# Keys-by-values in halves of 128 columns, a slot in another order: a gated-attention block on one Trainium2 core

## The chip, the cores and the metric

The kernel runs on one core of one Trainium2 chip. The metric is the device time of one execution in microseconds, lower being better. An execution has five engines at work: TensorE (matrix products, results in PSUM), VectorE, ScalarE, GpSimd, and SyncE, which only issues transfers.

## The reference

The input is 16 sequences of 256 tokens with 128 channels. A layer norm is followed by two branches whose results are added to the input:

```python
xn = layernorm(x)
# attention branch: a second norm, then
qk = silu(h @ Wqk.T + bqk);  v = silu(h @ Wv.T + bv)        # 32 and 256 wide
quad_q, lin_q, quad_k, lin_k = rope(qk * gamma + beta)      # four heads of 32
attn = relu(quad_q @ quad_k.T / 64 + bias) ** 2             # in groups of 64 tokens
quad_out = attn @ v
lin_kv = lin_k.T @ v / n                                    # per sequence: 32 x 256
lin_out = lin_q @ lin_kv
out = (silu(h @ Wg.T + bg) * (quad_out + lin_out)) @ Wo.T + bo   # and a norm over it
# feed-forward branch: xr, xk are mixes of xn with the token before
ffn = sigmoid(xr @ W_r.T) * (relu(xk @ W_k.T) ** 2 @ W_v.T)
```

## The kernel before

The 4096 tokens are worked on in eight units of 512 tokens (two sequences). A unit passes through all engines, and a *slot* `u` of the main loop is the time in which TensorE does unit `u`'s scores, attention, feed-forward and output, and unit `u + 1`'s transposes and projections. Each engine has its own program, an order written out by hand, and runs it strictly in that order; semaphores tie the programs together. A wait at the head of an engine's queue holds everything behind it.

TensorE's slot is: scores (line 991), transposes of the next unit (934), keys of the feed-forward (999), receptance (1009), query-key projection of the next unit (938 to 941), keys by values (1020), the quadratic part (1028), the linear part (1037), the next unit's rotary products (966) and gate projection (938 to 941), the second feed-forward product (1047), the output projection (1058) and the next unit's values (976 to 978). The float32 products are two instructions each.

Keys by values makes, for each of the two sequences, a 32x256 matrix in bank `p_kv`; it is made twice, into two neighbouring groups of 32 partitions, so that one evicting instruction of ScalarE (line 801) can write it to two groups of 32 partitions of `kvs` at once (the high part, rounded). VectorE writes the rest, what the rounding lost, to a third group (line 540, `low_kv`). The linear part contracts over these 96 rows with `lqs`, the queries as high part, low part (GpSimd, line 342) and, copied by a transfer that ScalarE's queue issues (740), the high part again.

The chain that feeds the next unit goes from the query-key projection to ScalarE's `silu_qk` (724, tile `s`), to GpSimd's `rotary_inputs` (331, tile `Z`), to TensorE's rotary product, whose bank `p_heads` is the same as `p_kv`. Behind `rotary_inputs` GpSimd takes `steps` (324), the difference of neighbouring tokens, from which VectorE's `mix` (517, 522) makes `xk` and `xr`. `gate` (551) multiplies attention's result by the gate; the output projection reads it. `rescale` (509) reads the bank of the transposed tokens, which is also that of the first half of the gate projection.

Of the kernel before, what the change touches and what calls it, by code (L numbers as in the profile page):

```python
# [45 lines left out]
def block_kernel(nc, x, weights, vectors, rows, consts, out):  # L46
# [8 lines left out]
    with ExitStack() as ctx:  # L55
# [134 lines left out]
        kv_done, kvh_ready, kv_ready = sem("kv_done"), sem("kvh_ready"), sem("kv_ready")  # L190
        lq_ready = sem("lq_ready")
# [22 lines left out]
        def _(sp):  # L214
# [60 lines left out]
        def _(pool):  # L275
# [123 lines left out]
            for u in range(units):  # L399
                if u + 2 < units:  # L400
                    rstds(u + 2)
                if u:
                    rstd3s(u - 1)
                    residuals(u)
# [6 lines left out]
                if u + 2 < units:  # L411
                    ratios(u + 2)
                if u:
                    squares(u)
                if u + 1 < units:
                    if u:
# [12 lines left out]
        def _(dve):  # L429
# [107 lines left out]
            def low_kv(u):  # L537
                for b in range(NB):
                    dve.wait_ge(kvh_ready, NB * u + b + 1)
                    dve.scalar_tensor_tensor(out=kvs[2 * QK:3 * QK, b, :],  # L540
                                             in0=p_kv[2 * b * QK:(2 * b + 1) * QK, 0:E],
                                             scalar=1.0 / SEQ, in1=kvs[0:QK, b, :].bitcast(F32),
                                             op0=ALU.mult, op1=ALU.subtract).then_inc(kv_ready, 1)

            def gate(u):
# [3 lines left out]
                for c in range(EC):  # L549
                    dve.wait_ge(att_done, EC * u + c + 1)  # L550
                    dve.tensor_tensor(gated[:, c, :], p_att[:, c, :], g[u % 2][:, c, :], ALU.mult  # L551
                                      ).then_inc(gated_ready, 1)
# [79 lines left out]
            normalize_mixed()  # L632
            flip_ratios(1)
            normalize(1)
            transposed_mixed()
            linear_keys(0, (0, 1, 2))
            mix(0)

            for u in range(units):
                if u == 0:  # L640
                    low_part(1)
                    linear_keys(0, (3,))
# [5 lines left out]
                else:  # L648
                    if u + 2 < units:
                        stats(u + 2)  # L650
                        variances(u + 2)
                    out_norm(u - 1)
                    linear_keys(u, (0, 1))
                    if u + 1 < units:
                        low_part(u + 1)
                    linear_keys(u, (2, 3))
                    if u + 1 < units:
                        rescale(u + 1)
                    output(u - 1)
                    low_kv(u)  # L660
                if u + 1 < units:
# [6 lines left out]
                    feed_forward(u)  # L668

            u = final  # L670
            dve.wait_ge(g_ready, EC * (u + 1))
            dve.wait_ge(o_done, u)
            dve.wait_ge(att_done, EC * (u + 1))
            for b in range(NB):
                at = slice(b * SEQ, (b + 1) * SEQ)
                for c in range(EC):
                    dve.tensor_tensor(gated[:, c, at], p_att[:, c, at], g[u % 2][:, c, at], ALU.mult
                                      ).then_inc(gated_ready, 1)
# [472 lines left out]
```

## Time and profile before

| | |
|---|---|
| median of 3 runs | 126.53 us (126.26 to 127.02) |
| the profiled execution: its own time, its span | 126.52 us, 124.7 us |
| busy share of the span: TensorE matmuls, VectorE, ScalarE, GpSimd | 93%, 79%, 74%, 67% |
| instructions | 2947 |
| granted TensorE clock | full speed in all 40 slices |

The span runs from the first to the last instruction of the program; the execution's own time holds 1.8 us more around it. A busy share is a mean over stages, so the rows below are from single stretches. A matmul's shown duration overlaps with that of its neighbours; the chain of waits shows what each adds. "PEld" is TensorE's weight loading.

### The profile page before, as it was taken

How to read it: one execution, taken by the hardware profiler on the slowest of the kernel's cores; microseconds unless marked ns; L12 is line 12 of the kernel's file. 1: busy time of each engine (PE TensorE's matmuls, PEld its weight loads, DVE VectorE, ACT ScalarE, POOL GpSimd, SP SyncE). 2: the span in 40 equal slices, each digit the busy share in tenths (PEclk: the TensorE clock that was granted, in tenths of full speed). 3: DMA queues.
4: the chain of work that ended last, by engine and by line, in shares of the span. 5: the costliest groups of instructions: out<-in, count | busy, mean ns of one | idle time of the engine just before them, and what ended most of it. 6: DMA issues, size and time to landing. Idle time of an engine off the chain costs nothing.

```text
span 124.7 us, 2947 instructions
## 1 busy us (share of the span) xinstructions
PE 116.5 (93%) x932; PEld 92.3 (74%) x932; DVE 97.9 (79%) x327; ACT 92.9 (74%) x193; POOL 83.7 (67%) x101
## 2 busy tenths in 40 slices
PE   6998949999999999999999999999999999999940
PEld 2465836799688977797689968897779768977930
DVE  0869699989967998879967996799884896587582
ACT  0647957699988798878889698879887883978140
POOL 5579358889793996489675969399648736566040
PEclk9999999999999999999999999999999999999999
DMA  3965330002330511124021502030113002101102
GB/s 105 294 121 160 116 105 8 0 21 58 113 92 1 143 47 33 56 74 118 0 84 30 165 0 87 6 105 3 50 39 80 25 0 84 26 0 34 50 0 87
DMA packets 12208, 8.18 MB, mean 66 GB/s; under 512 B 2081, under 2 KB 10786, under 8 KB 12194
## 3 DMA queue, kind: packets, MB, share of 16 engines
q1 hardware_dynamic: 10672, 6.80, 19.0%
q10 hardware_dynamic: 1522, 1.20, 3.9%
q8 instruction: 7, 0.11, 0.4%
q14 instruction: 7, 0.06, 0.1%
HBM read 5.36 MB, written 2.11 MB: 60 GB/s over the span
## 4 chain that ended last, share of the span: by engine, by line
PE 81%; DVE 2%; ACT 1%; issue 0%; DVEq 0%
PE ps L1028 13%; PE ps L1058 12%; PE ps L1020 6%; PE ps L999 6%; PE ps L1009 6%; PE ps L1047 5%; PE ps L966 5%; PE ps L941 4%; PE ps L939 4%; PE ps L938 4%; PE ps L991 3%; PE ps L1037 3%; PE ps L934 3%; PE ps L977 3%; PE ps L978 3%; PE ps L976 3%
## 5 line engine op out<-in xcount | busy, mean ns | idle before, releaser
L342 POOL TENSOR_TENSOR lqs<-qb,lqs 32x512 fp32r<-32x512 f32 x8 | 10.1, 1267 | 13.5 <-ACT lqs L736 11.9
L1028 PEld LDWEIGHTS ps<-a,v 128*128 128x128 f32 x128 | 14.9, 191 | 3.3 <-issue 3.3
L1028 PE MATMUL ps<-a,v 128*128 128x128 f32 x128 | 16.4, 281 | 0.0
L1058 PE MATMUL ps<-wo,gated 128*128 128x128 f32 x128 | 15.7, 276 | 0.1
L1058 PEld LDWEIGHTS ps<-wo,gated 128*128 128x128 f32 x128 | 14.9, 192 | 0.3 <-issue 0.3
L331 POOL TENSOR_TENSOR Z<-s,cst 64x512 f32<-64x512 f32 x7 | 8.8, 1264 | 7.7 <-ACT s L724 7.7
L551 DVE TENSOR_TENSOR gated<-ps,g 128x512 f32<-128x512 f32 x14 | 9.0, 686 | 6.0 <-PE ps L1037 6.0
L766 ACT ACTIVATE v<-ps 128x512 f32<-128x512 f32 x16 | 9.3, 592 | 5.2 <-PE ps L978 4.5
L294 POOL TENSOR_TENSOR rstd<-var,mhalf 128x8 f32<-128x8 f32 x7 | 12.0, 1717 | 1.6 <-DVE var L462 1.6
L938 PE MATMUL ps<-xhi,whi 128*128 128x512 f32 x24 | 12.9, 537 | 0.0
L1009 PEld LDWEIGHTS ps<-w,xr 128*128 128x128 f32 x64 | 8.4, 191 | 3.8 <-issue 3.7
L748 ACT ACTIVATE g<-ps,pbias 128x512 f32<-128x512 f32 x16 | 10.8, 675 | 0.5
L534 DVE STREAM_TRANSPOSE lk<-ps 32x128 f32<-32x128 f32 x32 | 10.2, 320 | 1.0
L351 POOL TENSOR_TENSOR xb<-X,row 128x512 f32<-128x512 f32 x8 | 10.3, 1281 | 0.0
L999 PE MATMUL ps<-xk,w 128*128 128x512 f32 x16 | 8.4, 604 | 1.7 <-DVE xk L517 1.7
L710 ACT ACTIVATE xa<-X,shift,rstd 128x128 f32<-128x128 f32 x24 | 9.8, 481 | 0.0
L976 PE MATMUL ps<-whi,xhi 128*128 128x256 f32 x32 | 9.6, 301 | 0.0
L324 POOL TENSOR_TENSOR step<-xnT 128x512 f32<-128x512 f32 x8 | 8.3, 1037 | 1.9 <-DVE xnT L489 1.9
L941 PE MATMUL ps<-xlo,whi 128*128 128x512 f32 x24 | 9.6, 399 | 0.0
L365 POOL TENSOR_TENSOR rest<-ffn,xb 128x512 f32<-128x512 f32 x7 | 9.0, 1282 | 0.8
L939 PE MATMUL ps<-xhi,wlo 128*128 128x512 f32 x24 | 9.4, 393 | 0.0
L732 ACT ACTIVATE kb<-ps 32x512 f32<-32x512 f32 x8 | 4.7, 591 | 6.2 <-PE ps L966 6.2
(108 smaller groups left out, 316.9 us busy)
## 6 DMA issues: line engine op xcount, KB each, us to landing
X<-in_x SPq DMA_DIRECT2D x7, 256.0 KB, 4.1
Q<-ratio_rows SPq DMA_DIRECT2D x7, 256.0 KB, 3.4
out_y<-Y SPq DMA_DIRECT2D x7, 256.0 KB, 2.2
lqs<-lqs ACTq DMA_DIRECT2D x8, 64.0 KB, 2.0
ratio_rows<-qT SPq DMA_DIRECT2D x28, 0.5 KB
w<-in_weights SPq DMA_DIRECT2D x1, 320.0 KB, 10.0
w<-in_weights SPq DMA_DIRECT2D x1, 288.0 KB, 3.7
row<-in_rows ACTq DMA_DIRECT2D x1, 192.0 KB, 5.8
```

The source lines that it names most:

```text
L294: pool.tensor_tensor(rstd[n % 2][:], var[n % 2][:], mhalf[:], ALU.pow).then_inc(rstd_ready, 1)
L351: pool.tensor_tensor(xb[:], X[u % NX][:], ln2b.unsqueeze(1).to_broadcast([P, NT, D]), ALU.add).then_inc(xb_ready, 1)
L534: dve.transpose(lk[q4 * BLOCK:(q4 + 1) * BLOCK, :, :], by_token[:, q4, :, :]).then_inc(lk_ready, 1)
L748: act.activation(g[n % 2][:, c, :], p_g[:, c, :], ACT.Silu, bias=pbias[:, c:c + 1]).then_inc(g_ready, 1)
L938: pe.matmul(dst, whi[:, at:at + P], xhi[:], start=True, stop=False)
L939: pe.matmul(dst, wlo[:, at:at + P], xhi[:], start=False, stop=False)
L941: return pe.matmul(dst, whi[:, at:at + P], xlo[:], start=False, stop=True)
L976: pe.matmul(dst, xhi[:, at], whi[:, wv], start=False, stop=False, skip_group_check=True)
L999: pe.matmul(p_k, w[:, W_K:W_K + D], xk[:].rearrange("p b n -> p (b n)"), start=True, stop=True).then_inc(k_done, 1)
L1009: last = pe.matmul(p_r[:, tile(t)], xr[:].rearrange("p b n -> p (b n)")[:, tile(t)], w[:, W_R:W_R + D], start=True, stop=True)
L1028: pe.matmul(p_att[:, c, tile(t)], v[:, t, c * P:(c + 1) * P], a2[:, t, :], start=(t == 0), stop=False, skip_group_check=True)
L1058: last = pe.matmul(bank[:, tile(t)], gated[:, c, tile(t)], wo[:, c, :], start=False, stop=(c == EC - 1), skip_group_check=True)
```

## The change

- `keys_by_values` makes each sequence's matrix once, in two halves of 128 columns, each in a partition group of its own; it stands ahead of the next unit's query-key projection, which the gate projection now follows directly. On TensorE `linear` stands behind `rotary_heads`.
- ScalarE evicts in four pieces of 32x128, and then copies the whole high part to the second group of `kvs`. `high_kv` goes ahead of `silu_qk`, `silu_gate` directly behind it, `sigmoid` behind that. The queries' high part (`high_queries`) and the transfer's issue move to the end of the slot.
- VectorE's `low_kv` has four pieces. `mix(u + 1)` goes ahead of `gate(u)`, which works by sequences in four pieces of 128x256, as the last slot already did; statistics are taken a slot earlier.
- The output projection starts when the first sequence is gated. GpSimd's order changes, and VectorE's ahead of the first slot.

```diff
@@ GpSimd
-            for u in range(units):
-                if u + 2 < units:
-                    rstds(u + 2)
-                if u:
-                    rstd3s(u - 1)
-                    residuals(u)
+            rstds(2)
+            shifts(2)
+            half_ratios(2)
+            ratios(2)
+            rests(0)
+            rstds(3)
+
+            for u in range(1, units):
+                rstd3s(u - 1)
+                low_queries(u, rstd3_ready, u)
                 if u + 2 < units:
                     shifts(u + 2)
                     half_ratios(u + 2)
-                if u and u + 1 < units:
+                    ratios(u + 2)
+                squares(u)
+                if u + 1 < units:
                     rotary_inputs(u + 1)
                     steps(u + 1)
...
+                if u + 3 < units:
+                    rstds(u + 3)
+                else:
+                    pool.wait_ge(mix_ready, 2 * min(u + 2, units))
+                residuals(u)
                 if u + 1 < units:
-                    if u:
-                        low_queries(u + 1, kact_ready, u + 1)
-                    else:
-                        low_queries(1, q_ready, 2)
                     rests(u)
@@ VectorE
             def low_kv(u):
                 for b in range(NB):
...
+                    for c in range(EC):
+                        at = slice((EC * b + c) * QK, (EC * b + c + 1) * QK)
+                        wide = slice(c * P, (c + 1) * P)
+                        dve.wait_ge(kvh_ready, EC * (NB * u + b) + c + 1)
+                        dve.scalar_tensor_tensor(out=kvs[2 * QK:3 * QK, b, wide], in0=p_kv[at, 0:P],
+                                                 scalar=1.0 / SEQ, in1=kvs[0:QK, b, wide].bitcast(F32),
+                                                 op0=ALU.mult, op1=ALU.subtract).then_inc(kv_ready, 1)
...
             normalize_mixed()
+            linear_keys(0, (0,))
+            transposed_mixed()
             flip_ratios(1)
             normalize(1)
-            transposed_mixed()
-            linear_keys(0, (0, 1, 2))
             mix(0)
...
                 if u == 0:
                     low_part(1)
-                    linear_keys(0, (3,))
+                    linear_keys(0, (1, 2, 3))
...
                 else:
-                    if u + 2 < units:
-                        stats(u + 2)
-                        variances(u + 2)
                     out_norm(u - 1)
-                    linear_keys(u, (0, 1))
+                    linear_keys(u, (0, 1, 2, 3))
                     if u + 1 < units:
                         low_part(u + 1)
-                    linear_keys(u, (2, 3))
-                    if u + 1 < units:
                         rescale(u + 1)
                     output(u - 1)
                     low_kv(u)
+                    if u + 2 < units:
+                        flip_ratios(u + 2)
+                    if u + 3 < units:
+                        stats(u + 3)
+                        variances(u + 3)
                 if u + 1 < units:
+                    mix(u + 1)
                     gate(u)
-                    if u and u + 2 < units:
-                        flip_ratios(u + 2)
-                    mix(u + 1)
@@ ScalarE
             def high_kv(u):
...
                 for b in range(NB):
-                    act.activation(kvs[0:2 * QK, b, :], p_kv[2 * b * QK:2 * (b + 1) * QK, 0:E],
-                                   ACT.Identity, scale=1.0 / SEQ).then_inc(kvh_ready, 1)
+                    for c in range(EC):
+                        at = slice((EC * b + c) * QK, (EC * b + c + 1) * QK)
+                        act.activation(kvs[0:QK, b, c * P:(c + 1) * P], p_kv[at, 0:P], ACT.Identity,
+                                       scale=1.0 / SEQ).then_inc(kvh_ready, 1)
+                act.wait_ge(kvh_ready, NB * EC * (u + 1))
+                act.activation(kvs[QK:2 * QK, :, :], kvs[0:QK, :, :].bitcast(F32), ACT.Identity
+                               ).then_inc(kv_copied, 1)
...
                 keys_relu(u)
-                sigmoid(u)
+                high_kv(u)
                 if u + 1 < units:
                     silu_qk(u + 1)
-                high_kv(u)
+                    silu_gate(u + 1)
+                sigmoid(u)
                 if u == 0:
                     centre_output()
+                output_bias(u, [p_o] if u < final else p_last)
                 if u and u + 2 < units:
                     normalize(u + 2)
-                output_bias(u, [p_o] if u < final else p_last)
                 if u + 1 < units:
                     move_heads(u + 1)
-                    silu_gate(u + 1)
                     value_biases(u + 1)
+                    high_queries(u + 1)
+                    copy_queries(u + 1)
@@ TensorE
                 for t in range(2):
                     for b in range(NB):
-                        for r in (2 * b, 2 * b + 1):
-                            last = pe.matmul(p_kv[r * QK:(r + 1) * QK, 0:E], lk[:, 2 * b + t, :],
-                                             v[:, 2 * b + t, :], start=(t == 0), stop=(t == 1))
+                        for c in range(EC):
+                            last = pe.matmul(p_kv[(EC * b + c) * QK:(EC * b + c + 1) * QK, 0:P],
+                                             lk[:, 2 * b + t, :], v[:, 2 * b + t, c * P:(c + 1) * P],
+                                             start=(t == 0), stop=(t == 1))
...
                 receptance(u)
+                keys_by_values(u)
                 if u + 1 < units:
                     project_qk(u + 1)
-                keys_by_values(u)
+                    project_gate(u + 1)
                 quadratic(u)
-                linear(u)
                 if u + 1 < units:
                     rotary_heads(u + 1)
-                    project_gate(u + 1)
+                linear(u)
                 mix_values(u)
                 project_output(u, [p_o] if u < final else p_last)
```

## Rows read from the trace of the kernel before

**Rows 1.** Engines' busy time in one slot: stretch, length, busy us and instructions by engine.
```profile
core 0: us, PE busy (x) PEld busy (x) DVE busy (x) ACT busy (x) POOL busy (x), PEclk, DMA share, GB/s
...
70.41:83.86 13.45, 13.45 (x115) 11.04 (x117) 11.39 (x40) 11.36 (x23) 10.13 (x12) 1.00 0.19 59
```

**Rows 2.** The chain of waits, a slot's start and a steady slot: start, us, what.
```profile
29.92 0.61 PE ps L991 x16
...
70.41 0.61 PE ps L991 x16
...
72.47 0.89 PE ps L1009 x8
...
74.06 1.00 PE ps L1020 x16
75.06 1.98 PE ps L1028 x16
...
77.52 0.86 PE ps L966 x2
...
79.77 0.89 PE ps L1047 x8
80.66 1.79 PE ps L1058 x16
82.44 0.12 PE ps L976
...
83.86 0.61 PE ps L991 x16
```

**Rows 3.** Timeline of ScalarE in that slot: start, us, line, output and input.
```profile
74.12 0.68 ACT L724 ACTIVATE s<-ps,pbias 64x512 f32<-64x512 f32 x1
75.13 0.78 ACT L801 ACTIVATE kvs<-ps 64x256 fp32r<-64x256 f32 x2 [0.33 <-PE ps L1020]
75.81 1.64 ACT L710 ACTIVATE xa<-X,shift,rstd 128x128 f32<-128x128 f32 x4
...
79.53 0.57 ACT L736 ACTIVATE lqs<-ps 32x512 fp32r<-32x512 f32 x1
...
80.13 0.52 ACTq L740 DMA_DIRECT2D lqs<-lqs  x1
```

**Rows 4.** Timeline of GpSimd in that slot.
```profile
74.88 1.26 POOL L331 TENSOR_TENSOR Z<-s,cst 64x512 f32<-64x512 f32 x1 [1.07 <-ACT s L724]
76.10 1.03 POOL L324 TENSOR_TENSOR step<-xnT 128x512 f32<-128x512 f32 x1
```

**Rows 5.** Timeline of VectorE in that slot.
```profile
78.75 0.71 DVE L517 SCALAR_TENSOR_TENSOR xk<-step,vec,xnT 128x512 f32<-128x512 f32 x1
79.38 0.75 DVE L522 SCALAR_TENSOR_TENSOR xr<-step,vec,xnT 128x512 f32<-128x512 f32 x1
```

**Rows 6.** The chain of waits in the last slot.
```profile
116.31 0.49 PE ps L1037 x4
...
116.93 0.77 DVE gated L677 x2
...
117.83 2.04 PE ps L1058 x16
```

**Rows 7.** Timeline of VectorE ahead of and in the first slot.
```profile
13.38 0.21 DVE L496 STREAM_TRANSPOSE qT<-q 128x32 f32<-128x32 f32 x1 [1.09 <-POOL q L317]
...
15.23 1.02 DVE L534 STREAM_TRANSPOSE lk<-ps 32x128 f32<-32x128 f32 x3
16.35 0.75 DVE L517 SCALAR_TENSOR_TENSOR xk<-step,vec,xnT 128x512 f32<-128x512 f32 x1
17.02 0.75 DVE L522 SCALAR_TENSOR_TENSOR xr<-step,vec,xnT 128x512 f32<-128x512 f32 x1
17.80 0.69 DVE L502 TENSOR_TENSOR xlo<-ps,xhi 128x512 fp32r<-128x512 f32 x1
...
20.33 0.69 DVE L509 TENSOR_TENSOR xnT<-ps,Q 128x512 f32<-128x512 f32 x1
```

**Rows 8.** Transfers: issue, KB each, us from issue to landing.
```profile
X<-in_x SPq DMA_DIRECT2D x7, 256.0 KB, 4.1
```

More of the change, by code:

```diff
@@ L261, in _ @@
                     store(u - 1)
-                if u + 2 < units:
+                if u == 0:
+                    store_ratio(2)
+                    spread_ratio(2)
+                if u and u + 2 < units:
                     store_ratio(u + 2)
@@ L548, in gate @@
                     dve.wait_ge(o_done, u)
[L549 to L552, printed above, removed]
+                dve.wait_ge(att_done, EC * (u + 1))
+                for b in range(NB):
+                    at = slice(b * SEQ, (b + 1) * SEQ)
+                    for c in range(EC):
+                        dve.tensor_tensor(gated[:, c, at], p_att[:, c, at], g[u % 2][:, c, at], ALU.mult
+                                          ).then_inc(gated_ready, 1)
             def feed_forward(u):
@@ L668, in _ @@
                     feed_forward(u)
+                    if u == 0:
+                        stats(3)
+                        variances(3)
             u = final
[L671 to L678, printed above, removed]
+            gate(u)
             feed_forward(u)
@@ L746, in silu_gate @@
                     if n >= 2:
-                        act.wait_ge(gated_ready, EC * (n - 1))
+                        act.wait_ge(gated_ready, NB * EC * (n - 1))
                     act.activation(g[n % 2][:, c, :], p_g[:, c, :], ACT.Silu, bias=pbias[:, c:c + 1]
                                    ).then_inc(g_ready, 1)
-                    if n and c == 0:
-                        copy_queries(n)
             def value_biases(n):
@@ L850, in _ @@
             move_heads(0)
+            high_queries(0)
             for u in range(units):
@@ L1018, in keys_by_values @@
                     for b in range(NB):
-                        for r in (2 * b, 2 * b + 1):
-                            last = pe.matmul(p_kv[r * QK:(r + 1) * QK, 0:E], lk[:, 2 * b + t, :],
-                                             v[:, 2 * b + t, :], start=(t == 0), stop=(t == 1))
+                        for c in range(EC):
+                            last = pe.matmul(p_kv[(EC * b + c) * QK:(EC * b + c + 1) * QK, 0:P],
+                                             lk[:, 2 * b + t, :], v[:, 2 * b + t, c * P:(c + 1) * P],
+                                             start=(t == 0), stop=(t == 1))
                 last.then_inc(kv_done, 1)
@@ L1052, in project_output @@
                 share = NT // len(banks)
-                for h, bank in enumerate(banks):
-                    pe.wait_ge(obias_ready, u + h + 1)
-                    pe.wait_ge(gated_ready, EC * (u + 1 + h))
-                    for t in range(h * share, (h + 1) * share):
-                        for c in range(EC):
-                            last = pe.matmul(bank[:, tile(t)], gated[:, c, tile(t)], wo[:, c, :],
-                                             start=False, stop=(c == EC - 1), skip_group_check=True)
-                    last.then_inc(o_done, 1)
+                for t in range(NT):
+                    h = t // share
+                    if t % share == 0:
+                        pe.wait_ge(obias_ready, u + h + 1)
+                    if t % HT == 0:
+                        pe.wait_ge(gated_ready, EC * (NB * u + t // HT + 1))
+                    for c in range(EC):
+                        last = pe.matmul(banks[h][:, tile(t)], gated[:, c, tile(t)], wo[:, c, :],
+                                         start=False, stop=(c == EC - 1), skip_group_check=True)
+                    if t % share == share - 1:
+                        last.then_inc(o_done, 1)
             warm_up()
```

19 lines of the change are left out of this document (6 added, 13 removed).

## The prediction

> **What bounds the kernel now.** I read the busy time of one steady slot first. In the slot from 70.41 to 83.86 us TensorE is busy for all 13.45 us, while VectorE (11.39), ScalarE (11.36) and GpSimd (10.13) have two to three us to spare [rows 1]. Then the chain of waits: from the first steady slot, which begins at 29.92, it runs through TensorE alone, one piece ending where the next begins, until the last slot [rows 2]. So each us taken from TensorE is a us gained, as long as nobody makes TensorE wait, and each wait on another engine that exceeds its present slack costs its whole excess. Then I read the timelines of ScalarE, GpSimd and VectorE in the same slot for the durations along the new order [rows 3, 4, 5], the chain of the last slot, where TensorE does wait for the gating [rows 6], VectorE's order in the first slot [rows 7], and the landing of the token loads [rows 8]. All positions below count from the start of a slot (70.41 in the rows).
>
> **What TensorE saves.** Eight keys-by-values products are 16 instructions of 256 columns, 1.00 us [rows 2]. An instruction of 128 columns takes 0.112 (16 in 1.79, line 1058), so one of 256 would take some 0.215, and 16 in 1.00 means four side by side: four rounds of 0.215 and 0.14 to get in and out. With 128 columns each the rounds are 0.112: 4 x 0.112 + 0.14 = 0.59, a saving of 0.41 a slot. Should something else set the round, the saving is 0; both ends are kept. The other matmuls are the same, so unhindered the slot would be 13.04, in the new order: receptance to 2.95, keys by values to 3.54, query-key projection (0.70) to 4.24, gate projection, quadratic, rotary and linear (2.25 for gate and rotary together, 1.98, 0.48) to 8.95, line 1047 (0.89) to 9.84, output projection (1.78) to 11.62, values (1.42) to 13.04.
>
> **What the new order makes the output projection wait for.** Two edits meet. Linear now ends at 8.95, and only 0.89 of other matmul work lies between it and the output projection; before, it was 3.14 (77.52 to 80.66). And on VectorE `mix(u + 1)` now stands ahead of `gate(u)`, so the gating also waits for `step`, which waits for GpSimd's rotary input, which waits for ScalarE's `silu_qk(u + 1)`, which now stands behind the whole of `high_kv(u)` with its copy. Step by step:
>
> - 3.54 keys by values end; ScalarE starts 0.07 later, as now (75.06 to 75.13): 3.61.
> - Four pieces of 32x128. The pair of 64x256 takes 0.78, 0.39 each, one after the other; 512 columns take 0.57 (line 736), so 256 columns more cost 0.18 and 128 fewer take off 0.09: 0.295 each, 1.18 for four [rows 3]. Ends: 1.56 if halving saves nothing; 0.82 if they overlap as the second of the pair does with its successor (75.81 is 0.68 behind 75.13, 0.10 before the pair's end): 0.18 apart and 0.28 for the last. I take 1.18, since both of the known pair and all of these read other partitions than the one before. To 4.79, and 0.03 (an estimate, under the 0.07 above, since no other engine takes part) for ScalarE to wait for its own results: 4.82.
> - The copy into the second 32 partitions, 32x512: 0.57 as line 736, and 0.02 to the next: `silu_qk` starts at 5.41 instead of 3.71 (74.12), and takes 0.68: 6.09.
> - GpSimd starts 0.08 later (74.80 to 74.88): 6.17. Rotary input to step 1.22, step 1.03 [rows 4]: 8.42.
> - VectorE: 0.05 (an estimate, a little under the 0.07 and 0.08 of the hand-overs above), `xk` 0.63 to `xr` [rows 5], `xr` to the gating 0.67 if it overlaps as `xk` does, 0.78 if not. In the first slot `xr` at 17.02 is followed only at 17.80 by an operation on PSUM that comes behind line 534 [rows 7]; the gating would likewise come behind a PSUM read from the upper partitions, line 540's last piece. I take 0.78: the gating starts at 9.88.
> - Two pieces of 128x256 (the first sequence) 0.77, then 2.17 until the 16 output matmuls have ended (117.70 to 119.87; 1.78 when they need not wait) [rows 6]: 10.65, 12.82. The second sequence's pieces follow at the same pace and are ahead of the matmuls that need them. Values 1.42: 14.24.
>
> The choice of 0.78 has a rule beside it. The Trainium skill, VectorE: DVE Perf Modes, section "Two Vector instructions with no wait between them", says that an instruction whose input starts in another group of 32 partitions than the last read of that memory is held until its predecessors are done; here that is 0.78, without it 0.67 and a slot of 14.13.
>
> So the slot becomes 14.24 instead of 13.45, **0.79 longer**, although TensorE has 0.41 less to do. By the low ends (0.82, 0.47 for an overlapped copy, 0.67) it is 13.65; by the high ends 14.6. Six slots (1 to 6) have this shape: +4.7, between +1.2 and +7.0.
>
> **First and last slot.** The last slot has no `mix` and no `silu_qk`; it keeps the 0.41. In the first, one key transpose instead of three precedes `mix(0)` (1.02 of transposes leave, [rows 7]) and the copy into `xnT` moves partly into VectorE's idle time ahead of 13.38: `xk` starts some 1.45 earlier than 16.35. But the gate projection now follows the query-key projection, and its bank must first be read by `rescale(1)`, which started at 20.33 and has two more transposes (0.70) between it and `xk`: 20.33 - 1.45 + 0.70 = 19.58, with 0.69 of its own 20.27. Gate, rotary, quadratic and linear from there 4.71 more, 24.98, then 0.13 + 0.77 + 2.17 + 1.42 as above: the second slot starts at 29.5 instead of 29.92. I take the 0.4 as gained, between 0 and 1.86 (1.45 + 0.41, if the rescaling were no hindrance).
>
> **Sum**, against the profiled execution's 126.52, which is the median of the runs (126.53) too: 126.52 - 0.4 + 4.7 - 0.4 = **130.4 us**.
>
> **Edits costed at nothing.** Transposing all four key quarters, the rescaling and `low_kv` in four pieces all lie in VectorE's time before 6; the statistics, variances and the ratio's flip come next and are covered by the wait for `step` (8.42). VectorE's slot grows by some 0.3 to 11.7 of 14.24; without the cover their excess would land on the gating. ScalarE gains 0.40 + 0.59 of work, and the queries' DMA (0.52 to issue) now stands behind a wait for ScalarE's own copy with `silu_values` behind it: 11.36 + 1.51 = 12.87 of 14.24, so its queue is full but not the bound; it would be only in a slot of 13.04. On GpSimd `residuals` moves behind `step` and `rstds`, so SP's load of X, which waits for it behind the two ratio transfers, leaves late in the slot; it lands 4.1 us after issue [rows 8], and its statistics are read only in the middle of the next slot. If it were late, `mix` would be late by as much. Rotary needs Z at 6.17 + 1.26 = 7.43, and TensorE comes to it at 7.62: 0.2 of slack, and anything beyond it is absorbed by the later wait.
>
> **The rivals.**
> 1. *ScalarE's small pieces overlap* (0.82 instead of 1.18, and 0.10 more at the copy's end). For it: the overlap behind 75.53; against it: none within the pair. Slot 13.76: 126.52 - 0.8 + 6 x 0.31 = 127.6. The Trainium skill, ScalarE: Activation LUTs, section "What ACT_TABLE_LOAD costs", gives such an overlap: "Back-to-back ACTIVATEs overlap by ≈ 93 ns"; by that the slot would be 13.85 (estimate). The pair in the trace does not show it.
> 2. *The gating is not late at all* (the other side). If `step` comes early enough, the gating starts 0.13 after linear (116.80 to 116.93), at 9.08, and the slot is 9.08 + 0.77 + 2.17 + 1.42 = 13.44, what it was. Then only first and last slot count: 126.52 - 0.8 - 0.1 = 125.6, faster. It decides when the gating is 0.79 earlier than my sum; even the low ends leave it at 9.29, so the prices of `Z` and `step` would have to fall as well. Between this and the low ends lie slots of 13.45 to 13.65, 126 to 127.1: no change.
> 3. *The rounds don't shorten*, the weight loads setting them: 0.41 more in all eight slots, 133.7. For it: 16 loads stand beside the 16 matmuls; against it: the 64-column scores do 16 instructions in 0.61 [rows 2].
>
> **Chances.** Forecast 0.55 (129.4 to 131.4), rival 1 0.17 (127.2 to 128.5), between rival 2 and the low ends 0.10, rival 2 itself 0.08, rival 3 0.10. A measurement of this kernel tells about 0.5% (0.6 us) from no change: faster 0.08, same 0.10, slower 0.82. The range runs from 126.2 to 132.0, leaving rivals 2 and 3 out.
>
> **What would show it.** Right: a slot of 14.2 with a gap of some 0.9 on TensorE ahead of the output projection in each, released by the gating; keys by values at 0.59; `silu_qk` starting 5.4 into the slot; VectorE idle ahead of `xk`, released by GpSimd's `step`. Wrong: TensorE without gaps and slots of 13.0; `silu_qk` before 4.5; the gating released by linear; or TensorE waiting for something not named here, such as the rescaling or the value biases.

## The result, and the profile after

The changed kernel takes 131.63 us (median of 4 runs, 131.22 to 132.04) where the kernel before took 126.78 beside it on the same chip (126.26 to 127.08): a ratio of 1.037 with an interval of 1.032 to 1.042, so it is slower. The profiled execution took 131.22, its span 129.3; before, 126.52 and 124.7.

The six steady slots went from 13.45 us to 14.29 (slot 1 from 13.58 to 14.38), which is 4.98 in all. What lies behind the start of the last slot went from 14.03 to 13.51, a gain of 0.52; only 0.15 of it lies ahead of the output projection, which starts 6.98 into that slot instead of 7.13, and 0.37 lies behind SyncE's issue of the last stores (2.89 to the end of the span instead of 3.26), which the change does not touch. The second slot starts 0.11 later than before. 4.98 - 0.52 + 0.11 = 4.57 of span, and 4.6 is what the two spans differ by.

The busy time of the steady slot that answers to [rows 1] (TensorE, its weight loads, VectorE, ScalarE, GpSimd):

```profile
core 0: us, PE busy (x) PEld busy (x) DVE busy (x) ACT busy (x) POOL busy (x), PEclk, DMA share, GB/s
72.99:87.28 14.29, 13.52 (x116) 11.32 (x117) 12.86 (x44) 12.38 (x26) 10.25 (x11) 1.00 0.14 44
```

TensorE is no longer busy all the time: 0.77 of the slot is a gap, at full clock. Where it lies is seen in TensorE's timeline of this slot (start, us, line, output and input; in brackets the idle time ahead and what ended it):

```profile
72.92 0.69 PE L1004 MATMUL ps<-qb,kb 128*64 128x64 f32 x16
...
75.88 0.64 PE L1034 MATMUL ps<-v,lk 128*32 128x128 f32 x16
...
78.65 1.95 PE L1043 MATMUL ps<-a,v 128*128 128x128 f32 x16
80.60 1.10 PE L979 MATMUL ps<-Z,heads 128*128 128x512 f32 x2
81.13 1.04 PE L1053 MATMUL ps<-lqs,kvs 96*128 96x256 f32 x4
82.01 1.05 PE L1063 MATMUL ps<-wf,kact 128*128 128x128 f32 x8
83.83 2.02 PE L1076 MATMUL ps<-wo,gated 128*128 128x128 f32 x16 [0.77 <-DVE gated L562]
...
87.21 0.69 PE L1004 MATMUL ps<-qb,kb 128*64 128x64 f32 x16
```

A shown duration overlaps with the next one, so the starts tell what the slot loses against the 13.04 that the prediction gives TensorE alone. The output projection starts 1.82 behind line 1063, where 0.88 is enough (79.61 to 80.49 in the kernel before): 0.94. The rotary product starts 1.95 behind the quadratic part, where 1.78 is enough (in the runs below in which it does not wait), and linear follows it after 0.53 instead of 0.46: 0.24. The values start 1.78 behind the output projection instead of 1.71. That is 1.25 in all, the whole of 14.29 - 13.04.

Linear (line 1053) now runs only one group ahead of the output projection (1076), and the output projection waits for the gating. The output projection's wait stands in seven slots, 0 to 6, 5.4 us in all. Positions below count from 72.99, since the chain of waits puts a slot's start 0.07 later than this timeline. The other engines in the same slot, ScalarE first (compare [rows 3]):

```profile
76.59 1.15 ACT L808 ACTIVATE kvs<-ps 32x128 fp32r<-32x128 f32 x4 [0.40 <-PE ps L1034]
77.77 0.63 ACT L811 ACTIVATE kvs<-kvs 32x512 fp32r<-32x512 f32 x1
78.43 0.68 ACT L729 ACTIVATE s<-ps,pbias 64x512 f32<-64x512 f32 x1
```

GpSimd ([rows 4]):

```profile
79.19 1.26 POOL L335 TENSOR_TENSOR Z<-s,cst 64x512 f32<-64x512 f32 x1 [1.88 <-ACT s L729]
80.41 1.04 POOL L328 TENSOR_TENSOR step<-xnT 128x512 f32<-128x512 f32 x1
```

VectorE ([rows 5]):

```profile
80.46 1.01 DVE L474 TENSOR_SCALAR minus<-mv 128x4 f32<-128x4 f32 x1
81.48 0.75 DVE L524 SCALAR_TENSOR_TENSOR xk<-step,vec,xnT 128x512 f32<-128x512 f32 x1
82.15 0.74 DVE L529 SCALAR_TENSOR_TENSOR xr<-step,vec,xnT 128x512 f32<-128x512 f32 x1
82.93 1.42 DVE L562 TENSOR_TENSOR gated<-ps,g 128x256 f32<-128x256 f32 x4
```

Read as one staircase: keys by values, four pieces and a copy on ScalarE, `silu_qk`, `Z`, `step`, `xk`, `xr`, gating, output projection. The chain of waits names its end, in slot 6:

```profile
107.76 0.08 POOL Z L335
...
108.98 1.05 POOL step L328
...
110.06 0.75 DVE xk L524
...
111.84 0.43 DVE gated L562
...
112.41 2.02 PE ps L1076 x16
...
118.42 0.57 PE ps L1034 x16
...
121.02 0.71 PE ps L1053 x4
121.73 0.99 PE ps L1063 x8
...
122.77 2.04 PE ps L1076 x16
```

The last rows, from 118.42, answer to [rows 2, 6]: keys by values is 0.57 instead of 1.00, and in the last slot, which has no `mix`, the output projection starts 0.05 after its predecessor. Of the 0.43 saved there only 0.15 is left at the output projection: linear starts 2.10 behind the quadratic part instead of 1.81, just behind the end of ScalarE's copy at 120.87.

```profile
120.24 0.63 ACT L811 ACTIVATE kvs<-kvs 32x512 fp32r<-32x512 f32 x1
```

### The profile page after: what moved, and what is told of

Read it like the earlier page. It is cut to its first block and busy times, and to the rows that moved or that the text cites. A ratio compares the mean times of both kernels' runs of the same rounds, so it can differ in the third digit from the quotient of the medians.

```text
span 129.3 us, 3011 instructions
## 1 busy us (share of the span) xinstructions
PE 116.5 (90%) x932; PEld 94.0 (73%) x932; DVE 106.4 (82%) x357; ACT 100.6 (78%) x217; POOL 84.1 (65%) x101
## 5 line engine op out<-in xcount | busy, mean ns | idle before, releaser
L335 POOL TENSOR_TENSOR Z<-s,cst 64x512 f32<-64x512 f32 x7 | 8.9, 1265 | 13.3 <-ACT s L729 13.3
L1043 PE MATMUL ps<-a,v 128*128 128x128 f32 x128 | 15.7, 276 | 0.0
L562 DVE TENSOR_TENSOR gated<-ps,g 128x256 f32<-128x256 f32 x32 | 11.3, 417 | 1.5 <-PE ps L1053 1.3
L808 ACT ACTIVATE kvs<-ps 32x128 fp32r<-32x128 f32 x32 | 8.6, 269 | 4.5 <-PE ps L1034 3.9
L376 POOL TENSOR_TENSOR rstd<-var,mhalf 128x4 f32<-128x4 f32 x7 | 7.1, 1021 | 7.0 <-DVE var L583 7.0
L576 DVE BATCH_NORM_STATS2 st<-ps 128x6 f32<-128x128 f32 x28 | 6.2, 285 | 5.7 <-PE ps L1076 5.7
L951 PE MATMUL ps<-xhi,whi 128*128 128x512 f32 x24 | 10.4, 432 | 0.0
L524 DVE SCALAR_TENSOR_TENSOR xk<-step,vec,xnT 128x512 f32<-128x512 f32 x8 | 6.0, 749 | 5.3 <-POOL step L328 5.2
L762 ACT ACTIVATE ps<-row 128x512 f32<-128x512 f32 x16 | 9.0, 592 | 1.7 <-DVE gated L562 1.5
L550 DVE SCALAR_TENSOR_TENSOR kvs<-ps,kvs 32x128 fp32r<-32x128 f32 x32 | 9.2, 288 | 1.2 <-ACT kvs L808 0.2
L755 ACT ACTIVATE g<-ps,pbias 128x512 f32<-128x512 f32 x16 | 10.0, 672 | 0.0
```

The costliest lines, as they stand in the source:

```text
L755: act.activation(g[n % 2][:, c, :], p_g[:, c, :], ACT.Silu, bias=pbias[:, c:c + 1]).then_inc(g_ready, 1)
L951: pe.matmul(dst, whi[:, at:at + P], xhi[:], start=True, stop=False)
L1043: pe.matmul(p_att[:, c, tile(t)], v[:, t, c * P:(c + 1) * P], a2[:, t, :], start=(t == 0), stop=False, skip_group_check=True)
```

## The experiments

All compute the full reference. Positions count from a slot's start. The kernel before ran beside each of them, at 126.73 to 127.35 us; a ratio is to the kernel before beside it.

The theory: in the changed kernel the slot is set by the staircase above. The rivals: linear itself, too close to the output projection; or VectorE, ScalarE or the rounds of TensorE.

**The copy behind `silu_qk`** takes one step out of the staircase and nothing else.

```diff
-                high_kv(u)            # pieces and copy
+                high_kv(u)            # pieces
                 if u + 1 < units:
                     silu_qk(u + 1)
+                copy_kv(u)
+                if u + 1 < units:
                     silu_gate(u + 1)
```

> The changed kernel with one edit: the copy of the high part goes behind silu_qk instead of ahead of it. Theory (a chain from the evictions to the output projection, each us of it a us of the slot): silu_qk starts 0.66 us earlier (0.63 of the copy and its wait), the slot falls by 0.66 to 13.63, the time by 6 x 0.66 to about 127.7 us. Rival (the gating or TensorE's order sets the slot, ScalarE's order does not matter): slot 14.29, time 131.6.

Measured: 127.54 us, ratio 1.0049 (1.0011 to 1.0087), slots of 13.66: 0.63 less for the copy of 0.63, and TensorE's wait is 0.39 instead of 0.77:

```profile
81.98 2.02 PE L1080 MATMUL ps<-wo,gated 128*128 128x128 f32 x16 [0.39 <-DVE gated L562]
```

What leaves ScalarE's order ahead of `silu_qk` leaves the slot. The wait fell by only 0.38. The other 0.25 lies at the rotary product, which in the changed kernel waits for `Z`: it starts 1.95 after the quadratic part there and 1.78 here, and linear follows it after 0.53 there and 0.46 here, so that TensorE reaches line 1063 at 8.84 instead of 9.09 behind its first scores.

**Linear ahead of rotary**, in the changed kernel, so that linear's results come earlier:

```diff
                 quadratic(u)
+                linear(u)
                 if u + 1 < units:
                     rotary_heads(u + 1)
-                linear(u)
```

> The changed kernel with one edit: on TensorE linear stands ahead of rotary again. Theory (the gating waits for the mix, not for linear): the gating starts where it did, 9.94 us into the slot; slot 14.29, time 131.6 us. Rival (linear is too close to the output projection): linear ends 0.86 earlier, and the slot falls by 0.4 to 0.86, the time to 126.5 to 129.

Measured: 131.62 us, ratio 1.0348 (1.0293 to 1.0403), slots of 14.28. TensorE arrives earlier at the output projection and waits there by that much longer:

```profile
84.26 2.02 PE L1076 MATMUL ps<-wo,gated 128*128 128x128 f32 x16 [1.01 <-DVE gated L562]
```

Linear's place doesn't set the slot of the changed kernel.

**Gating ahead of `mix`** takes the gating out of the staircase.

```diff
                 if u + 1 < units:
-                    mix(u + 1)
                     gate(u)
+                    mix(u + 1)
```

> The changed kernel with one edit: the gating stands ahead of the mix again. Theory (the gating waits for silu_qk, rotary input, step and mix): the gating starts 0.13 us after the linear part, some 9.1 us into the slot instead of 9.94, so the slot falls from 14.29 to 13.44 and the time by 6 x 0.85 to about 126.5 us. Rival (ScalarE's five evictions or the halves themselves cost the time): slot stays at 14.29, time at 131.6. Rival (linear behind rotary is what is late): slot 13.9 or more, since the gating cannot start before linear ends.

Measured: 130.59 us without one run of 285.86, which the comparison leaves out; ratio 1.0272 (1.0214 to 1.0331), steady slots of 13.93 to 14.01, and 15.03 in slot 1. The size missed, and the timelines of VectorE and GpSimd show why:

```profile
81.67 1.42 DVE L562 TENSOR_TENSOR gated<-ps,g 128x256 f32<-128x256 f32 x4 [0.69 <-PE ps L1053]
83.00 1.41 DVE L524 SCALAR_TENSOR_TENSOR xk<-step,vec,xnT 128x512 f32<-128x512 f32 x1
```

```profile
82.59 1.27 POOL L355 TENSOR_TENSOR xb<-X,row 128x512 f32<-128x512 f32 x1
```

The gating is now released by linear, as the theory had it, and the output projection starts 1.20 behind line 1063 instead of 1.82. But `mix` comes after it, `xk` takes 1.41 instead of 0.75 beside GpSimd's addition, the output's statistics and the next slot's key transposes are late, and TensorE waits for the keys instead:

```profile
75.25 0.65 PE L1034 MATMUL ps<-v,lk 128*32 128x128 f32 x16 [0.27 <-DVE lk L541]
```

That and the wait for `Z`, no longer covered by a later one, make up the difference: keys by values starts 0.34 later than in an undisturbed slot, rotary 0.16 later behind the quadratic part, and linear 0.07 later behind rotary.

**Gating first, and GpSimd's addition kept behind `mix`**, to take the long `xk` away:

```diff
-                else:
-                    pool.wait_ge(mix_ready, 2 * min(u + 2, units))
+                pool.wait_ge(mix_ready, 2 * min(u + 2, units))
                 residuals(u)
```

> The run with the gating first, and one edit: GpSimd's residuals wait for the mix in every slot, not only in the last ones. Theory (there xk took 1.41 us instead of 0.75 because GpSimd's addition of 128x512 ran beside it, and VectorE's later work then held the next slot's keys by values): xk takes 0.75 again, the slot falls from 14.0 to 13.4, the time from 130.7 to about 127. Rival (xk is long for another reason, its wait or its place behind the gating): xk 1.4, slot 14.0.

Measured: 131.64 us, ratio 1.0353 (1.0323 to 1.0383), slots of 14.1 where 13.4 was expected. `xk` is 0.74 again, so the addition was what held it. But the addition and the sum behind it (`rest`) are now late, and the sum meets another small operation of VectorE, 0.95 instead of 0.17:

```profile
73.23 0.95 DVE L582 TENSOR_SCALAR var<-mv 128x4 f32<-128x4 f32 x1
```

The loss was moved, not removed: TensorE still waits for the keys, 4.2 us in eight waits.

**`silu_qk` ahead of all of `high_kv`**: the staircase without pieces and copy.

```diff
-                high_kv(u)
                 if u + 1 < units:
                     silu_qk(u + 1)
+                high_kv(u)
+                if u + 1 < units:
                     silu_gate(u + 1)
```

> The changed kernel with one edit: silu_qk goes ahead of the whole of high_kv again. Theory: silu_qk starts when the query-key projection ends, 4.3 us into the slot instead of 5.44, the mix is done by 8.8, and the gating is then released by linear at 9.1: slot 13.44, time about 126.5 us, as in the run with the gating first, though nothing on VectorE is moved. Rival (the evictions, now later by 1.4 us, hold rotary through low_kv, or linear through the copy): slot between 13.6 and 14.3.

Measured: 129.79 us, ratio 1.0205 (1.0136 to 1.0273), slots of 14.09 to 14.13, except slot 1 with 14.82 and slot 6 with 13.43. VectorE's timeline, a steady slot and then slot 6, which has no statistics to take:

```profile
78.44 1.25 DVE L550 SCALAR_TENSOR_TENSOR kvs<-ps,kvs 32x128 fp32r<-32x128 f32 x4 [0.94 <-ACT kvs L808]
...
81.35 0.75 DVE L524 SCALAR_TENSOR_TENSOR xk<-step,vec,xnT 128x512 f32<-128x512 f32 x1
...
106.64 1.25 DVE L550 SCALAR_TENSOR_TENSOR kvs<-ps,kvs 32x128 fp32r<-32x128 f32 x4 [1.13 <-ACT kvs L808]
108.83 0.75 DVE L524 SCALAR_TENSOR_TENSOR xk<-step,vec,xnT 128x512 f32<-128x512 f32 x1 [0.95 <-POOL step L328]
```

GpSimd's `step` was ready at 80.60, but VectorE stood 0.94 for the later pieces at `low_kv`, took the ratio's flip and the statistics (1.6) after it, and came to `xk` only at 81.35. In slot 6 nothing stands between, `xk` waits for `step`, and the slot is 13.43, where 13.44 was expected of all. Slot 5 shows that VectorE's order is not the only hindrance. It has no statistics either, `xk` waits for `step` there too, and linear releases the gating; yet the slot is 14.10, because the values wait for ScalarE's value biases (line 762) and start 2.44 behind the output projection instead of 1.78:

```profile
99.63 0.38 PE L990 MATMUL ps<-whi,xhi 128*128 128x256 f32 x1 [0.42 <-ACT ps L762]
```

ScalarE's queue is late there, since `silu_qk` at its head waits 1.26 for the query-key projection; slot 6 has no normalization (1.65) for a later unit and escapes. So removing the staircase is worth what the theory says in the one slot in which neither VectorE's nor ScalarE's order is in the way.

**That, and `low_kv` behind the flip and the statistics:**

```diff
                     output(u - 1)
-                    low_kv(u)
                     if u + 2 < units:
                         flip_ratios(u + 2)
...
                         variances(u + 3)
+                    low_kv(u)
```

> The run with silu_qk first, and one edit more: on VectorE the ratio's flip, statistics and variances stand ahead of low_kv instead of behind it. Theory (in that run VectorE idled 0.94 us for the later evictions and the statistics behind them came ahead of the mix): the mix starts 7.3 us into the slot instead of 8.2, and the gating is released by linear, 9.1: slot 13.44, time about 126.5 us. Rival (ScalarE, whose queries' transfer is issued just ahead of silu_values, has become the bound): slot 13.9 or more.

Measured: 137.42 us, ratio 1.0846 (1.0805 to 1.0888), slots of 15.92, but 14.11 and 13.43 in slots 5 and 6 (slot 5 with the same wait for the value biases). A clear miss. The small operations of the variances fall beside `Z` and `step` and take 0.72 and 1.01, so the work put ahead of `low_kv` takes 3.15 (66.93 to 70.08) instead of the 1.63 that it took behind it; rotary waits 1.24 for `low_kv`, and then `xk` meets GpSimd's addition; VectorE and GpSimd:

```profile
71.35 2.05 DVE L524 SCALAR_TENSOR_TENSOR xk<-step,vec,xnT 128x512 f32<-128x512 f32 x1
```

```profile
71.58 1.27 POOL L355 TENSOR_TENSOR xb<-X,row 128x512 f32<-128x512 f32 x1
```

**That, with linear ahead of rotary, the value biases earlier and the queries' transfer behind `silu_values`:**

```diff
                 quadratic(u)
+                linear(u)
                 if u + 1 < units:
                     rotary_heads(u + 1)
-                linear(u)
...
-                if u == 0:
-                    copy_queries(0)
+                copy_queries(u)
...
-                    move_heads(u + 1)
                     value_biases(u + 1)
+                    move_heads(u + 1)
                     high_queries(u + 1)
-                    copy_queries(u + 1)
```

> The same with three edits more: linear ahead of rotary, value biases ahead of move_heads, the queries' transfer issued behind silu_values. Theory: linear ends at 8.1 us and the gating is done by 9.7, when TensorE comes to the output projection at 9.8; the slot is TensorE's own 13.04 to 13.2, the time 124 to 125 us, below both kernels. Rival (ScalarE's 12.4 us of work in a slot and its waits): slot 13.4 or more, time above 126.

Measured: 135.98 us, ratio 1.0729 (1.0686 to 1.0773), slots of 15.9, but 13.32 and 13.33 in slots 5 and 6, where 13.04 to 13.2 was expected of all. With linear ahead, it is linear that waits for `low_kv` (1.45); the statistics remain the difference between the slots of 15.9 and those of 13.3. In slot 5 the value biases no longer hold the values. What is left there is the rest of the staircase: the gating (103.18) follows `xr` (102.40) by 0.78.

**The order alone**: the changed kernel with its halves undone (256 columns, two evictions, no copy).

```diff
-                    for c in range(EC):
...
-                        act.activation(kvs[0:QK, b, c * P:(c + 1) * P], p_kv[at, 0:P], ACT.Identity,
...
+                    act.activation(kvs[0:2 * QK, b, :], p_kv[2 * b * QK:2 * (b + 1) * QK, 0:E],
...
```

> The changed kernel with the halves undone: keys by values of 256 columns into doubled partitions, two evictions, no copy; the new order stays. Theory (the chain through the evictions sets the slot): keys by values end 0.41 later, but silu_qk starts 0.6 us earlier, since 0.79 us of evictions stand ahead of it instead of 1.81: slot 13.67, and 0.41 lost in the first and last slot: about 128.7 us. Rival (the new order alone, by the gating's place behind linear and mix, costs the time and the halves gain): slot 14.7, time 134.

Measured: 128.83 us, ratio 1.0157 (1.0115 to 1.02), slots of 13.86 where 13.67 was expected. TensorE and VectorE:

```profile
79.67 1.04 PE L1043 MATMUL ps<-lqs,kvs 96*128 96x256 f32 x4
```

```profile
80.85 1.42 DVE L560 TENSOR_TENSOR gated<-ps,g 128x256 f32<-128x256 f32 x4
```

Here the gating starts at 80.85, 0.14 behind linear's last matmul (79.67 + 1.04 = 80.71), and not 0.78 but 0.88 behind `xr`: linear releases it. So the new order has a floor of its own, linear and then gating, and with 256 columns that floor is 13.86; take off the 0.43 that the halves save, and it is the 13.43 seen above.

**The halves alone**: the kernel before with four halves, four pieces, the copy and `low_kv` in four, its order kept.

```diff
-                    act.activation(kvs[0:2 * QK, b, :], p_kv[2 * b * QK:2 * (b + 1) * QK, 0:E],
-                                   ACT.Identity, scale=1.0 / SEQ).then_inc(kvh_ready, 1)
+                    for c in range(EC):
...
+                act.activation(kvs[QK:2 * QK, :, :], kvs[0:QK, :, :].bitcast(F32), ACT.Identity
...
```

> The kernel before with one part of the change: keys by values in halves, the four evictions, the copy and low_kv in four pieces, every engine's order as before. Theory (the halves save TensorE 0.41 us a slot, and their longer eviction costs only where it is waited for): linear comes 1.98 us behind keys by values, low_kv's last piece ends some 0.2 us later than that, so a slot is 13.3 instead of 13.45, and 13.04 in the last: about 125.3 us; 123.3 if the eviction were quite hidden. Rival (the finer evictions cost the time, whatever the order): 126.7 or more.

Measured: 129.01 us, ratio 1.0186 (1.0141 to 1.023), slots of 13.70, where 13.3 was expected. The halves lose in the old order too, in another place: `low_kv` is 1.25 in four pieces instead of 0.87 in two, it stands behind the output's normalization, and linear waits for it.

```profile
78.53 0.71 PE L1048 MATMUL ps<-lqs,kvs 96*128 96x256 f32 x4 [0.42 <-DVE kvs L544]
```

**The halves, and `low_kv` ahead of the output's normalization:**

```diff
-                    output(u - 1)
                     low_kv(u)
+                    output(u - 1)
```

> The run with the halves alone, and one edit: on VectorE low_kv goes ahead of the output normalization instead of behind it. Theory (there TensorE waits 0.42 us a slot at linear for low_kv's last piece, which VectorE ends 0.3 after the copy, because the normalization's 1.1 us came first): low_kv then ends with the evictions and linear waits only for the copy, 0.1 us or less: slot 13.1 to 13.2, about 125 us. Rival (the evictions or the clock cost it, not VectorE's order): slot stays at 13.70, 129 us.

Measured: 127.89 us, ratio 1.0037 (1.0004 to 1.007), slots of 13.59, and 13.30 in slot 6; 13.1 to 13.2 was expected. TensorE's wait for `low_kv` is gone, but two of ScalarE's steps still hold it: linear starts 2.08 behind the quadratic part (1.81 in the kernel before), 0.14 after the copy has ended at 78.29, and the values start 1.91 behind the output projection (1.71 before), with the value biases only begun at 83.38.

**That, with linear between rotary and gate projection, and the value biases earlier:**

```diff
-                linear(u)
                 if u + 1 < units:
                     rotary_heads(u + 1)
+                linear(u)
+                if u + 1 < units:
                     project_gate(u + 1)
...
+                    value_biases(u + 1)
                     silu_gate(u + 1)
-                    value_biases(u + 1)
```

> The same with two edits more: linear between rotary and the gate projection, and the value biases ahead of the gates' silu. Theory: linear comes 0.86 later, when the copy is done, and still 2.3 us ahead of the output projection; the slot is TensorE's own 13.04 to 13.1, the time about 124 us, below the kernel before (126.8). Rival (ScalarE with 12.4 us of work, or VectorE behind its later normalization, takes over): slot 13.4 or more.

Measured: 127.24 us, ratio 1.0002 (0.9971 to 1.0033), slots of 13.60, but 13.39 in slot 1 and 13.06 in slot 6. ScalarE's two holds are gone, and slot 6 is what was expected of all. In the others VectorE has become the bound, through the statistics; TensorE's and VectorE's rows:

```profile
75.20 0.64 PE L1029 MATMUL ps<-v,lk 128*32 128x128 f32 x16 [0.30 <-DVE lk L535]
```

```profile
83.60 0.77 DVE L461 TENSOR_SCALAR var<-mv 128x4 f32<-128x4 f32 x1
```

The small operation of 0.77 (0.21 in the kernel before) ends when GpSimd's sum, 83.05 to 84.34, does.

**That, with the statistics a slot earlier and ahead of `low_kv`, the variances behind the output:**

```diff
-                    if u + 2 < units:
-                        stats(u + 2)
-                        variances(u + 2)
+                    if u == 1:
+                        stats(3)
+                        variances(3)
...
+                    if u + 3 < units:
+                        stats(u + 3)
                     low_kv(u)
                     output(u - 1)
+                    if u + 3 < units:
+                        variances(u + 3)
```

> The halves with low_kv first, linear behind rotary and the value biases earlier, and one edit more: from the second slot on, the statistics of the tokens are taken a slot earlier and in two places where VectorE idles, ahead of low_kv and ahead of the gating. Theory (in that run VectorE's work between the feed-forward and the key transposes, 13.6 us around, held keys by values by 0.30 us in each slot, but not in the last one without statistics, which took 13.05): VectorE waits for the output projection again ahead of the output's statistics, the slot is 13.1 to 13.2, the time some 3 us below that run's, about 124.3. Rival (VectorE's total of 12 us and the stalls beside GpSimd's operations bound the slot wherever the statistics stand): slot 13.5 or more.

Measured: 125.9 us, ratio 0.9882 (0.9829 to 0.9935): 1.2% faster than the kernel before. The slots came as expected, the time did not (124.3): slot 1 grew to 13.71, and what lies behind the last slot's start by 0.41. The steady slots are 13.20, TensorE is busy through all of them, and VectorE waits for the output projection again, so it has room there; the busy time of a slot, and VectorE's row:

```profile
70.51:83.71 13.20, 13.20 (x116) 11.10 (x117) 11.79 (x42) 12.23 (x26) 10.52 (x12) 1.00 0.23 68
```

```profile
82.32 0.89 DVE L568 BATCH_NORM_STATS2 st<-ps 128x6 f32<-128x128 f32 x4 [0.56 <-PE ps L1073]
```

Slots without statistics are 13.05. The 0.15 between them lies between quadratic and linear (2.50 here, 2.35 in slot 5), where rotary starts at 76.61, just behind `low_kv`'s end at 76.55. That `low_kv` holds it is read from this, and no run took it away.

## Why the prediction was right, and where it missed

The time of 131.63 lies within the whole range, but 0.2 above the 129.4 to 131.4 given to the forecast itself. The predicted rise was 3.9, the measured one 4.57 of span; 0.5 of the difference is the first slot.

**The mechanism** was right in the six steady slots: the gating, held by the staircase from keys by values, makes TensorE wait ahead of the output projection. Taking the copy out gave back what it takes, and moving linear alone gave nothing. Step by step, position or time as predicted and then as measured: keys by values 0.59, 0.57; ScalarE's start 3.61, 3.60; four pieces 1.18, 1.15; copy 0.57, 0.63; `silu_qk` 5.41, 5.44; `Z` 6.17, 6.20; `xk` 8.47, 8.49; `xr` to gating 0.78, 0.78; gating 9.88, 9.94; output projection's end 12.82, 12.86; slot 14.24, 14.29. Most of the 0.05 is the copy: a 32x512 eviction from PSUM was the row for its price [rows 3], and from `kvs` it costs 0.06 more. The gap is shown as 0.77, where some 0.9 was foreseen; by the starts, the output projection is 0.94 late.

**The term that missed** is the first slot: -0.4 predicted, +0.11 measured. Its step was that `xk` starts 1.45 earlier and that the rescaling then sets the slot. VectorE, TensorE and GpSimd there ([rows 7] is before):

```profile
13.57 1.93 DVE L484 TENSOR_SCALAR xa<-X,mv,rstd 128x128 f32<-128x128 f32 x4
15.42 0.74 DVE L524 SCALAR_TENSOR_TENSOR xk<-step,vec,xnT 128x512 f32<-128x512 f32 x1
...
19.42 0.69 DVE L516 TENSOR_TENSOR xnT<-ps,Q 128x512 f32<-128x512 f32 x1
...
25.68 1.42 DVE L562 TENSOR_TENSOR gated<-ps,g 128x256 f32<-128x256 f32 x4
```

```profile
18.63 0.65 PE L1034 MATMUL ps<-v,lk 128*32 128x128 f32 x16 [0.34 <-DVE lk L541]
...
26.58 2.02 PE L1076 MATMUL ps<-wo,gated 128*128 128x128 f32 x16 [0.74 <-DVE gated L562]
...
29.96 0.69 PE L1004 MATMUL ps<-qb,kb 128*64 128x64 f32 x16
```

```profile
13.61 1.04 POOL L328 TENSOR_TENSOR step<-xnT 128x512 f32<-128x512 f32 x1 [0.40 <-DVE xnT L496]
```

The rescaling came when predicted (19.42; predicted 19.58) and set nothing; that step of the prediction failed. The first slot has the staircase as well: from keys by values to the next slot it takes 11.33 (18.63 to 29.96), as in the steady slot (75.88 to 87.21). The prediction had applied it only from slot 1 on. And `xk` came 0.93 earlier, not 1.45: the four normalizations took 1.93 where they took 1.08 before, while GpSimd's `step` ran beside them until 14.65; before, `step` ran after them. Had `xk` come 1.45 earlier, the staircase from there would end at 29.44, 0.4 earlier than before: so the missing 0.5 is the size of this one move, and a gain of 0.4 would have come by another path than the one predicted, by chance. That the long normalizations are the cause was read from the rows and not tried.

The six slots gave 4.98 for the predicted 4.7. **The last slot** gave -0.52 for -0.4, and that it came near is luck: it was to keep the 0.41 of TensorE, but linear waits there too and 0.15 is left; the other 0.37 lies behind the last stores' issue, and why they ended sooner stays open.

**Costed at nothing.** `low_kv`, flip and statistics were indeed covered by the wait for `step`, and the sentence on what happens without the cover is what the run with `silu_qk` ahead of all of `high_kv` showed. But the cover didn't look as foreseen: in the slots with statistics VectorE isn't idle ahead of `xk`; `minus` stands there for 1.01 instead of 0.16 until `step` ends (in slot 6, without them, `xk` does wait for `step`, 2.73), so its busy time is 12.86 instead of the expected 11.7. ScalarE has 12.38, where 12.87 was expected. The slack of 0.2 at rotary was not there: it starts 1.95 behind the quadratic part instead of 1.78, 0.15 after `Z` ends at 80.45; the later wait absorbs it. X lands 4.0 us after issue, 4.1 before [rows 8], and nothing waits for it in a steady slot.

**The rivals.** ScalarE's pieces don't overlap (1.15 for four), which disposes of the first. The Trainium skill, ScalarE: Activation LUTs, section "What ACT_TABLE_LOAD costs", says that back-to-back ACTIVATEs overlap by about 93 ns; the pieces here do not, and the slot of 13.85 estimated from it is 0.44 short of the measured one. The rounds of TensorE do shorten (0.57), which disposes of the third. The second, a gating released by linear with a slot of 13.44, is a real floor: the changed kernel doesn't reach it, and slot 6 with `silu_qk` ahead does, at 13.43.

**Where the 0.84 comes from.** The order alone costs 0.41 a slot, because linear and the gating behind it stand next to the output projection (13.86 against 13.45). This is read from the trace; with `silu_qk` ahead, the run that also moved linear away, and made two further edits, took slot 6 only from 13.43 to 13.33, where the rest of the staircase takes over. The halves take 0.43 off that floor, and push `silu_qk` back by their two more pieces and the copy, so that the staircase overtakes it by 0.86. Part of TensorE's saving can be had: with the halves, the order before except for linear behind rotary, and ScalarE's and VectorE's lists fitted to the later high part, the slots from the third on gain 0.25 to 0.40 of the 0.43, and the whole run 1.45 us.

## What to carry to other kernels

When one engine is busy all the time, a saving on it is real only if every hand-over behind it keeps its slack: follow each moved step through all engines to the place where the busy engine reads the result. Undoing one wait seldom shows its worth, because the next engine's in-order list takes over; a slot in which that list is shorter (here the last ones) shows the floor for free, if one asks which engines have less to do in it: slot 5 lacks only the statistics, slot 6 ScalarE's normalization as well. Before moving small operations on VectorE, look at what GpSimd runs beside them.

## What the hardware showed that was not expected

Some VectorE operations take longer beside GpSimd's operations of 512 columns with two inputs (`xb`, `rest`, `step` of 128x512, `Z` of 64x512). `xk`, with two inputs from SBUF, took 1.41 and 2.05 beside the addition `xb`, 0.75 otherwise, and in both cases ended 0.55 after the addition did (84.41 and 83.86; 73.40 and 72.85). Single-input TENSOR_SCALARs of four columns took up to 1.04 beside `Z`, `step` or `rest`, 0.16 to 0.21 otherwise. The gating, `low_kv` and the statistics (BATCH_NORM_STATS2) kept their times beside the same operations, and `xk` kept its 0.75 beside the small `rstd` of 128x8. GpSimd can be the one that is longer: with the copy behind `silu_qk`, that `rstd` took 2.14 where `xk` is shown starting ahead of it (79.65 and 79.74), against 1.63 in the changed kernel, where `rstd` starts first (81.41 and 81.48). The Trainium skill, SBUF — State Buffer, section "SBUF: two separate sides", says that the two engines share a pair of ports as an exclusive lock, for VectorE's operations with two SBUF inputs or in a two-port mode, and that the one that starts first has it for its whole instruction. The traces agree in that the held operations end with GpSimd's or up to 0.55 behind it, and that those with an input from PSUM (the gating, `low_kv`) are not held; but in the run with the `xk` of 2.05, `xk` is shown starting 0.23 ahead of the addition (71.35 and 71.58) and is held all the same.

ScalarE's pieces of 32x128, each read from another group of 32 partitions, follow one another every 0.29 us at 0.27 each, without overlap, while the four 128x128 of line 715, all in the same partitions, take 0.49 each and 1.65 together. That the partition group makes the difference was not tried.
